# A new order of the small tasks inside the attention steps of a fused adaLN transformer block

### What is the reference?

```python
mod = (silu(c) @ wmod).reshape(8, 6, 1, -1)          # sa, ca, ga, sb, cb, gb
ga, gb = (2 * (g >= 0) - 1) * maximum(abs(g), 0.25)  # for both gates
h = layernorm(x) * (1 + ca) + sa
kv = h @ w_kv_down
q = [h @ w_q_down @ w_q_up, rope(h @ w_q_rope)]      # per head
k = [kv @ w_kv_up_k, rope(h @ w_k_rope)];  v = kv @ w_kv_up_v
x = x + ga * (softmax(q @ k.T / sqrt(32)) @ v) @ w_out
h = layernorm(x) * (1 + cb) + sb
x = x + gb * fwht(silu(h @ W1.T) * (h @ W3.T)) @ W2.T
```

### What was edited?

The first h, of sequence 0, is made by tasks of their own (`in0`, `in1`). The opening body also makes h of sequence 1, and each later body makes h of the sequence after the next, in steps 12 and 15 instead of steps 0 and 1 of the next body. A task now has a place within its step: at the head, ahead of the weighted sum (AT_BLOCK), behind it (PAST_BLOCK), or at the end. `maxT`, `k1` and `hT0` stand behind the weighted sum; `q0` moves from step 4 to step 1, `q1` and `k1` one step earlier, `v0` to step 9, `out1` to 13 and `v1` to 15. VectorE reads `kvrope` in three pieces over steps 3 and 4, and makes the low parts of q and k at the places of `READ_AT`. The four operations on the gates move from VectorE to GpSimd, as five. `y_gated` has a buffer of its own. The layer-norm statistics and the order of GpSimd's work change with it.

```diff
-        y_gated = h_raw[:, :, :].rearrange("p a (t d) -> p (a t) d", d=D)
+        y_gated = sb("y_gated", [P, TT, D])[:, :, :]
         y_last = attn[:, :, :].rearrange("p a (t d) -> p (a t) d", d=D)
-        gate_in, gate_row, gate_sign = inv[0:B, 0, :], inv[0:B, 1, :], attn[0:B, 0, :]
+        gate_in, gate_sign = (y_gated[0:B, 2 * i:2 * i + 2, :].rearrange("p t d -> p (t d)") for i in range(2))
...
-        TASKS = [
-            (0, "hT0", "ln"), (1, "hT1", "ln"), (2, "maxT1", "cur"), (3, "kvrope", "nxt"),
-            (4, "q0", "nxt"), (5, "k0", "nxt"), (6, "maxT2", "cur"), (7, "v0", "nxt"), (7, "fw0", "ffn"),
-            (8, "q1", "nxt"), (8, "fw1", "ffn"), (9, "k1", "nxt"), (9, "fw2", "ffn"), (10, "maxT3", "cur"),
-            (11, "out0", "prev"), (12, "out1", "prev"), (13, "v1", "nxt"), (13, "fw3", "ffn"),
-            (14, "maxT0", "nxt"),
+        AT_HEAD, AT_BLOCK, PAST_BLOCK, AT_END = range(4)
+        FIRST, SECOND = ("open", "nxt", "ln"), ("cur", "nxt", "ln")
+        MIDDLE, LAST = ("prev", "cur", "nxt", "ln"), ("prev", "cur", "ffn")
+        OPENING = [
+            (0, AT_BLOCK, "in0", "open"), (1, AT_BLOCK, "in1", "open"), (3, AT_BLOCK, "kvrope", "nxt"),
+            (4, AT_BLOCK, "q0", "nxt"), (5, AT_BLOCK, "k0", "nxt"), (7, AT_BLOCK, "v0", "nxt"), (8, AT_BLOCK, "q1", "nxt"),
+            (9, AT_BLOCK, "k1", "nxt"), (13, AT_BLOCK, "v1", "nxt"), (13, AT_END, "hT0", "ln"),
+            (14, AT_HEAD, "hT1", "ln"), (14, AT_BLOCK, "maxT0", "nxt"),
         ]
-        FIRST, SECOND = ("ln", "nxt"), ("cur", "ln", "nxt")
-        MIDDLE, LAST = ("prev", "cur", "ln", "nxt"), ("prev", "cur", "ln", "ffn")
+        STEADY = [
+            (1, AT_BLOCK, "q0", "nxt"), (2, PAST_BLOCK, "maxT1", "cur"), (3, AT_BLOCK, "kvrope", "nxt"),
+            (5, AT_BLOCK, "k0", "nxt"), (6, PAST_BLOCK, "maxT2", "cur"), (7, AT_BLOCK, "q1", "nxt"),
+            (8, PAST_BLOCK, "k1", "nxt"), (9, AT_BLOCK, "v0", "nxt"), (10, PAST_BLOCK, "maxT3", "cur"),
+            (11, AT_BLOCK, "out0", "prev"), (12, PAST_BLOCK, "hT0", "ln"), (13, AT_BLOCK, "out1", "prev"),
+            (14, PAST_BLOCK, "maxT0", "nxt"), (15, AT_HEAD, "v1", "nxt"), (15, AT_BLOCK, "hT1", "ln"),
+        ]
+        CLOSING = [
+            (2, AT_BLOCK, "maxT1", "cur"), (6, AT_BLOCK, "maxT2", "cur"), (7, AT_BLOCK, "fw0", "ffn"),
+            (8, AT_BLOCK, "fw1", "ffn"), (9, AT_BLOCK, "fw2", "ffn"), (10, AT_BLOCK, "maxT3", "cur"),
+            (11, AT_BLOCK, "out0", "prev"), (12, AT_BLOCK, "out1", "prev"), (13, AT_BLOCK, "fw3", "ffn"),
+        ]
+
+        def tasks_of(kinds):
+
+            return [t for t in {FIRST: OPENING, LAST: CLOSING}.get(kinds, STEADY) if t[3] in kinds]
         FIRST_BANKS = {
-            "hT0": (SCB, []), "hT1": (SCB + 1, []), "kvrope": (SCB + 2, []), "q0": (MISC, [(mod_sb, 2)]),
+            "in0": (SCB, []), "in1": (SCB + 1, []), "kvrope": (SCB + 2, []), "q0": (MISC, [(mod_sb, 2)]),
             "k0": (SCB, [(h_ready, 1)]), "v0": (MISC, [(lo_done, 1)]), "q1": (SCB + 2, [(kv_lo_done, 1), (rope_mul, 2)]),
             "k1": (PVB, [(w_hi_done, 2), (wq_lo_done, 1)]), "v1": (SCB, [(lo_done, 2)]), "maxT0": (MISC, [(v_evac, 1)]),
+            "hT0": (PVB, [(lo_done, 4)]), "hT1": (SCB + 2, [(lo_done, 3)]),
         }
...
-        NORMALISE_AT = [(7, 0), (7, 2), (8, 0), (8, 2), (11, 0)]
+        READ_AT = {(2, 0): "q0", (6, 2): "k0", (8, 0): "q1", (8, 3): "k1"}
+        AGGREGATE_AT = (8, 2)
+        STATS_FIRST = {(7, 0): 0, (7, 2): 1, (8, 0): 2, (8, 2): 3}
+        AGGREGATE_FIRST = (8, 3)
...
-                if k.kinds == SECOND:
-                    sp.wait_ge(gate_sb, 1)
-                    sp.dma_start(gates_dram, gate_row).then_inc(gates_sent, 16)
-                    sp.wait_ge(gates_sent, 16)
...
                 elif name[0] == "q":
+                    wait(pe, h_hi_done, DT * (k.b + 2))
+                    wait(pe, h_lo_done, DT * (k.b + 2))
...
+                        if (j, tile) == (0, max_tile):
+                            for name in k.at(s, AT_HEAD):
+                                task(k, name)
                         if (j, tile) == (2, score_tile):
-                            for name in k.at(s):
+                            for name in k.at(s, AT_BLOCK):
                                 task(k, name)
                             if s > 0 and k.cur:
                                 prob_v(k.b, s - 1)
                             if s == 0 and k.prev:
                                 prob_v(k.b - 1, STEPS - 1)
+                        if (j, tile) == (2, score_tile):
+                            for name in k.at(s, PAST_BLOCK):
+                                task(k, name)
                         if ahead if tile is max_tile else k.cur:
                             tile(j)
                         if tile is max_tile and ahead and k.kinds == FIRST:
-                            bank, count = (SCB, 2) if s < 13 else (PVB, 4)
-                            wait(pe, lo_done, count)
-                            nc.tensor.matmul(ps[:, bank, :], wkr_hi[:, 0, :], h_hi[:, 0, :], start=True, stop=True)
+                            if s < 13:
+                                bank = SCB
+                                pe.wait_ge(lo_done, 2)
+                            else:
+                                bank = SCB + 1
+                                pe.wait_ge(mod_sb, 4)
+                            nc.tensor.matmul(ps[:, bank, :], wkr_hi[:, 0, :], flat(wq_hi[:, :, :]), start=True, stop=True)
+                    for name in k.at(s, AT_END):
+                        task(k, name)
...
-                        if s in (1, 2) and j == 0 and k.kinds != FIRST:
-                            h_hi_part(k.b + 1, s - 1)
+                        if (s, j) == (0, 0) and k.prev:
+                            h_hi_part(k.b + 1, 1)
+                        if (s, j) == (13, 0) and k.ln and k.kinds != FIRST:
+                            h_hi_part(k.b + 2, 0)
...
-                        if j == J // 2:
-                            for name in k.at(s):
-                                read_task(k, name)
+                        for name in {0: k.at(s, AT_HEAD), J // 2: k.at(s, AT_BLOCK) + k.at(s, PAST_BLOCK)}.get(j, ()):
+                            read_task(k, name)
...
+                        if (s, j) == (2, 2) and k.prev:
+                            invert_sums(k.b - 1, 1)
+                        if k.nxt and k.cur:
+                            if (s, j) in READ_AT:
+                                read_task(k, READ_AT[s, j])
+                            if s == 4 and j in (0, 2):
+                                read_kvrope(k, 1 if j == 0 else 2)
                         if j == J - 1:
-                            for name in k.at(s):
-                                read_task(k, name)
+                            for name in k.at(s, AT_BLOCK):
+                                if name[0] not in "qk" or k.kinds == FIRST or name == "kvrope":
+                                    read_task(k, name)
                         if max_at(k, s):
                             reduce_max(*max_at(k, s), j)
-                        if k.nxt and (s, j) in NORMALISE_AT:
-                            t = NORMALISE_AT.index((s, j))
-                            if t == 0 and k.kinds == FIRST:
-                                dve.wait_ge(x_second, 16)
-                            if t == 0 and k.cur and k.normalised[1] == 0:
-                                dve.wait_ge(x_rest, 16 * (k.b + 1))
-                            layer_norm(k.b + 2, *k.normalised, t)
-                        if (s, j) == (2, 0) and k.prev:
-                            invert_sums(k.b - 1, 1)
-                        if (s, j) == (11, 2) and k.cur:
+                        if k.kinds == FIRST and (s, j) in STATS_FIRST:
+                            normed_statistics(1, STATS_FIRST[s, j])
+                        if k.kinds == FIRST and (s, j) == AGGREGATE_FIRST:
+                            aggregates(1)
+                        if k.kinds == SECOND and (s, j) in ((0, 2), (2, 2)):
+                            for t in (s, s + 1):
+                                normed_statistics(2, t)
+                        if k.kinds == MIDDLE and (s, j) == (0, 2):
+                            for t in (2, 3):
+                                normed_statistics(k.b + 2, t)
+                        if k.cur and k.b + 3 <= B and (s, j) == (14, 2):
+                            for t in (0, 1):
+                                normed_statistics(k.b + 3, t)
+                        if k.nxt and k.cur and (s, j) == AGGREGATE_AT:
+                            wait(dve, h_ready, DT * (k.b + 2))
+                            aggregates(k.b + 2)
+                        if (s, j) == (10, 2) and k.cur:
                             invert_sums(k.b, 0)
                     if k.ffn and s in (10, 11):
...
+            def read_kvrope(k, piece):
+                bank = k.bank("kvrope")
```

(145 more changed lines are left out.)

2 lines of the change are left out of this document (added).

### What does the profiler show before the change?

One profiled execution on the slowest core, in us unless ns is written; L12 is line 12 of the kernel. 1 busy time (PEld: TensorE's weight loads), 2 busy tenths in 40 slices (PEclk: granted clock), 3 DMA queues, 4 the chain that ended last, 5 costly groups with the idle time before them and its releaser, 6 DMA issues.

```text
span 801.3 us, 12395 instructions
## 1 busy us (share of the span) xinstructions
PE 784.0 (98%) x4260; PEld 538.7 (67%) x4260; DVE 519.2 (65%) x929; ACT 442.9 (55%) x853; POOL 385.7 (48%) x298
## 2 busy tenths in 40 slices
PE   7999999999999999999999999999999999999997
PEld 4655555655655655655655654579888898988987
DVE  6798878778778778778778775673433425343242
ACT  3267677577677677677677686742413224242331
POOL 3574664764764764764764741463341422334111
PEclk9899999999999999999999999999999999999999
DMA  5702423323323223223223234001010101101010
GB/s 188 195 5 90 102 68 115 78 68 116 76 68 119 73 68 118 74 68 94 71 68 97 69 89 166 19 16 40 2 34 0 33 0 33 33 0 33 0 33 27
DMA packets 44976, 52.99 MB, mean 66 GB/s; under 512 B 14328, under 2 KB 26424, under 8 KB 44928
## 3 DMA queue, kind: packets, MB, share of 16 engines
q1 hardware_dynamic: 43648, 51.75, 21.8%
q10 hardware_dynamic: 1280, 0.62, 0.3%
HBM read 16.39 MB, written 4.47 MB: 26 GB/s over the span
## 4 chain that ended last, share of the span: by engine, by line
PE 90%; DVE 5%; DMA 2%; POOL 1%; ACT 1%; SPq 1%; issue 0%; POOLq 0%; DVEq 0%; ACTq 0%
PE ps L509 29%; PE ps L626 17%; PE ps L535 15%; PE ps L618 14%; PE ps L690 11%; DVE maxima L979 2%; PE ps L515 2%; DMA w_raw<-w2t 1%; DVE rope_s L1002 1%; DVE trig L1001 1%; DVE kv L1008 1%; DMA stack<-parts 0%; PE ps L554 0%; PE ps L575 0%; DMA x<-x_in 0%
## 5 line engine op out<-in xcount | busy, mean ns | idle before, releaser
L979 DVE TENSOR_REDUCE maxima<-ps 128x1 f32<-128x512 f32 x512 | 319.7, 681 | 73.1 <-PE ps L618 72.7
L767 ACT ACTIVATE probs<-ps 128x512 f32<-128x512 f32 x512 | 271.9, 607 | 110.6 <-PE ps L626 110.5
L626 PE MATMUL ps<-stack 97*128 97x512 f32 x512 | 215.0, 424 | 1.1 <-ACT probs L767 1.1
L618 PE MATMUL ps<-stack 96*128 96x512 f32 x512 | 207.8, 406 | 3.9 <-DVE maxima L979 2.2
L626 PEld LDWEIGHTS ps<-stack 97*128 97x128 f32 x512 | 96.2, 189 | 127.4 <-ACT probs L767 75.0
L535 PE MATMUL ps<-probs,v_ones 128*32 128x512 f32 x1024 | 136.4, 605 | 0.0
L825 ACT ACTIVATE silu_sb<-ps 128x512 f32<-128x512 f32 x64 | 38.3, 598 | 161.9 <-PE ps L509 161.9
L1116 POOL CAST stack<-rope_rows 48x4096 fp32r<-48x4096 f32 (+1 forms) x32 | 113.3, 3552 | 18.2 <-DMA rope_rows<-r_hi 18.0
L618 PEld LDWEIGHTS ps<-stack 96*128 96x128 f32 x512 | 97.8, 191 | 29.7 <-DVE maxima L979 11.3
L1038 DVE TENSOR_TENSOR hid<-ps,silu_sb 128x512 f32<-128x512 f32 x64 | 44.2, 690 | 97.2 <-PE ps L509 90.2
L509 PE MATMUL ps<-h_hi,w_hi 128*128 128x512 f32 x256 | 80.9, 397 | 0.0
(11 more groups left out here) (122 smaller groups left out, 982.6 us busy)
## 6 DMA issues: line engine op xcount, KB each, us to landing
stack<-parts SPq DMA_DIRECT2D x190, 128.0 KB, 2.7
x<-x_in SPq DMA_DIRECT2D x8, 512.0 KB, 4.0
attn<-pv_sb SPq DMA_DIRECT2D x32, 128.0 KB
inv<-inv_dram SPq DMA_DIRECT2D x16, 256.0 KB
out<-x SPq DMA_DIRECT2D x7, 512.0 KB, 3.1
gate_now<-gates_dram SPq DMA_DIRECT2D x16, 128.0 KB, 3.7
wmod_sb<-wmod SPq DMA_DIRECT2D x1, 1024.0 KB, 8.1
w_raw<-w2t SPq DMA_DIRECT2D x1, 1024.0 KB, 5.8
```

The source lines that it names most:

```text
L618: nc.tensor.matmul(ps[:, MAXB + max_turn[at], :], stack[mg][0:MROW, 0, j, qt * P:(qt + 1) * P], stack[mg][0:MROW, 1, j, :], start=True, st ...
L626: nc.tensor.matmul(ps[:, SCB + sc_turn[at], :], stack[g][0:MROW + 1, 1, j, kt * P:(kt + 1) * P], stack[g][0:MROW + 1, 0, j, :], start=True ...
L767: nc.scalar.activation(probs[:, s % 2, j, :], ps[:, SCB + sc_turn[J * s + j], :], ACT.Exp, scale=SCALE).then_inc(exp_done, 1)
L979: nc.vector.tensor_reduce(out=maxima[mg % 2][:, TT * j + qt:TT * j + qt + 1], in_=ps[:, MAXB + max_turn[at], :], axis=AX.X, op=ALU.max).th ...
```

### How long did it take before?

| | us |
|---|---|
| median of the timed runs | 804.76 |
| time of the profiled execution | 803.13 |
| span of its profile | 801.3 |
| TensorE matmul busy | 784.0 (98%) |
| VectorE busy | 519.2 (65%) |
| ScalarE busy | 442.9 (55%) |
| GpSimd busy | 385.7 (48%) |
| one reduction of a maximum tile, L979, mean | 0.681 |
| one exponential tile, L767, mean | 0.607 |

### What was expected?

The prediction took TensorE, busy for 98% of the span, to bound the attention stage. Gains of 2, 1.2 and 0.9 us less a loss of 1 made 3.1 us off 804.8, given as 801.6 us, 8 times in 10 between 797 and 805.5.

### Faster or slower?

Slower: a run takes 2.6% more time than it did.

The changed kernel takes 825.33 us (median of 5 runs, 824.37 to 826.74), the kernel before beside it 803.55 us (802.29 to 805.13). The ratio is 1.0264, with a 95% interval of 1.0244 to 1.0283: 2.6% slower.

The account below looks back on a forecast made before the run.

Parts of the forecast that it names:

- The prediction's sum: Whole kernel: 2 + 1.2 + 0.9 - 1 = 3.1 us off 804.8, given as 801.6 us.
- TensorE bounds the stage: Attention stage: TensorE is busy for 98% of the span, and the new task order changes no matmul.
- only stalls can pay: Attention stage: with the matmuls unchanged, only stalls and hidden work can give time back.
- spreading the rotary reads over the next step: Rotary task's three VectorE reads, together on the chain: spreading them gives 2 us back of 6.1 us of weight-load waits.
- the low parts of h: VectorE's low parts of h arrive in time, since the q product comes a whole step later; no cost counted.
- the second k product (k1) behind the weighted sum: VectorE waits for it and ScalarE's copy before the fourth maximum tile: 0.15 us per sequence over seven, 1 us lost.
- the other short tasks behind the weighted sum: Transposed maxima and h tile: no cost in the sum; their delays appear only in the slower case of 810.5 us.
- the strongest way to the other side: Tasks behind weighted sums stall TensorE 0.7 us per sequence and transposed tile: 9.8 us lost, 810.5 us; slower by over 0.5%: 0.10.
- the gates on GpSimd: First sequence: four gate operations, 3.6 us in all, leave VectorE's reductions; counted as 1.2 us gained.
- the first pair of transposes is hidden in the opening: One pair of transposed tiles, two times 0.44 us, moves into the opening, where VectorE sets the pace: 0.9 us gained.
- Both terms: Gate operations off VectorE in the first sequence, 1.2 us, and one transposed pair moved into the opening, 0.9 us.

### Why was the prediction wrong?

The main cause of the 21.8 us: inside a step every read of a task has to be finished where TensorE is busy with the long weighted sum (1.0 us) or a long product. The change moved reads out of that stretch, in two ways that add up. Tasks behind the weighted sum (the transposes of maxima `maxT`, the second k product `k1` and the transposed h tile `hT0`) are read by ScalarE ahead of the exponential that TensorE needs next, and VectorE's low parts and rotary reads stand between reductions that TensorE waits for. With both of these put back and all else left changed the kernel took 803.44 us, against 803.65 for the kernel before beside it and 825.33 for the change. Putting back only the places of the tasks gave 818.08, only VectorE's reads 819.27. Times of steps below run from the start of one weighted sum to that of a later one, in sequence 3. (The prediction's sum, 804.8 less 3.1, is 801.7 us and not 801.6; nothing hangs on it.)

**That TensorE bounds the stage and that no matmul is added** held: the bare work did not change, and with both parts put back a middle sequence took 59.79 us, before the change 59.84. The conclusion drawn from it, that only stalls can pay, was right too; it should have been turned round, for new stalls could only cost.

**That spreading the rotary reads over the next step gives back 2 us** was the first step to fail, in sign. The three reads stood on the chain together (2.1 us), which I took for the harm. But the first of them ran beside the weighted sum, where VectorE otherwise has no maximum tile to reduce: tiles 0 to 2 of a step come ahead of it and tile 3 behind. Spread, two of them stood among the reductions of the next step, and VectorE was on the chain for 4.2 us without a break. The waits of the weight loads for maxima rose from 6.1 to 13.5 us, to which k1 added its share. With these reads and the low parts of q and k put back alone they were 9.2 us, and steps 3 to 5, which hold the rotary task, took 0.44 us less; with the tasks in front as well the waits were 4.2 us.

**The low parts of q and k** had no term in the sum: the prediction spoke only of the low parts of h, and between 50 and 490 us the changed kernel's waits indeed show none of TensorE for those. The low part of the first k product (k0), moved into step 6, holds the one bank that the small tasks share, and the transpose of maxima in step 6 waits for it. With the tasks in front of the weighted sum and the low parts late, steps 5 to 7 took 8.98 us against 7.65 with both put back. That is the main reason why the two parts together cost 3.17 us a sequence and give back only 1.04 and 0.68 when undone one at a time.

**That the second k product (k1) behind the weighted sum costs 0.15 us a sequence** had the right mechanism and a fifth of its size. With both parts put back and k1 alone behind the weighted sum, steps 7 to 9 took 0.73 us more and the kernel 808.2 us against 803.44. The chain is product, ScalarE's copy (0.60), VectorE's low part (0.69), reduction (0.61), and nothing on TensorE's side covered it; the 0.15 us was an estimate that no row supported.

**That the other short tasks behind the weighted sum cost nothing** was the largest miss in count. It was named as the strongest way to the other side, with 810.5 us and little weight. With VectorE's reads put back and the tasks left behind the weighted sum, the pairs of steps of the four transposes of maxima and of the transposed h tile took 0.30 to 0.38 us more each than with the tasks in front, because ScalarE works in order: for the maxima its copy (0.28) and its DMA issue (0.51), for the h tile its copy (0.78), stood ahead of the exponential that TensorE waited for. In the changed kernel with ScalarE reading these tasks one score tile later and nothing else altered, the pairs of steps of maxT1, maxT2 and maxT3 fell by 0.46 to 0.49 us each and the kernel took 817.14 us. Those of the h tile and of the fourth transpose (maxT0) rose by 0.12 and 0.19 us, since there the late copy holds the shared bank for the next product. The Trainium skill, "TensorE: Matmul & The Clock Gate" ("Architectural detail: the array is 16× 32×32, not 1× 128×128"), calls ScalarE's and VectorE's queues strict first in, first out. The trace agrees: in the changed kernel the exponential at 240.77 us starts right behind the DMA issue, although the matmul of a score tile had started at 239.57.

**That the gates on GpSimd give 1.2 us** could be read in part. The first sequence's stretch was 2.20 us shorter than a middle one before, and 2.76 us shorter with the gates on GpSimd and both parts put back. That would be 0.6 us, half of the estimate. But in the two other kernels with both parts put back the difference was 2.62 (k1 behind) and 2.26 us (three transposes behind and read late), so the figure is anywhere from 0.1 to 0.6 us. The prediction also left out that the layer-norm statistics moved to where the gates had been. No run moved the gates alone. **That the first pair of transposes is hidden in the opening, 0.9 us,** stays open: the profiles' first maximum tiles start anywhere from 26.70 to 29.16 us, and such differences are larger than the effect. Counted from that tile to the last weighted sum, the profile with both parts put back takes 487.84 us and the one before 488.90; 0.72 of the 1.06 us lie in sequences 1 to 5, which leaves 0.3 us for both terms, from one profile of each. Both terms together were put at 2.1 us, and the kernel that keeps both gained 0.2 us at ratio 0.9993 (0.9979 to 1.0006), so at most 1.7 us, if nothing else that stayed changed costs time.

The time of 825.33 us lies 20 us above the range of 797 to 805.5. The range treated the sum's terms as independent and small, where seven repetitions of a schedule with almost no slack multiply each error.

### What carries over to other kernels?

Where one engine is 98% busy, a task has two places: its own and its reader's. Ask of every moved task what its reader's engine must do right behind it, and move the reader to where the bottleneck engine waits for nothing behind it. With three transposes of maxima behind the weighted sum and their readers one tile later, all else as in the kernel of 803.44 us, this kernel took 800.52 us, 0.55% less than before (ratio 0.9945, 0.9925 to 0.9964).

A block of reads that shows up on the chain is not for that reason badly placed. Compare the distance between repeated marks (here, the starts of the weighted sums) step by step: it repeated within 0.05 us from sequence to sequence in nearly all pairs of steps and so showed each stall, where busy shares moved by two points.

The Trainium skill, "Perfetto Trace Analysis" ("Optimization Strategy"), says that the same gap repeating can mean too few buffers. Here the gaps repeated seven times, and order alone removed them with the same banks; whether more banks would have, no run shows.

### What did the runs show that was not expected?

A transpose of 16 columns of maxima costs TensorE 0.11 us in front of the weighted sum and almost nothing behind it where its reader comes late, since the first tile behind it loses about 0.2 us (0.43 against 0.24 us) with or without the transpose.

Issuing one DMA of 16 rows of maxima held ScalarE for 0.51 us, nearly the length of an exponential tile (0.60).

Two edits (the tasks in front of the weighted sum again, VectorE's reads at their own step again) that give back 1.04 and 0.68 us of a sequence when made alone give back 3.17 together.
